# Second graph convolution: sum the rows first, multiply group by group in the sum, keep the result by columns

## The diff under test

In the dense stage the transposes and products for the second convolution, the table `rel`, and their copies and stores go; `sum1` is set to zero instead. The second sum gathers rows of `xl` itself. For each finished group it loads both the sums and `xl`, transposes both, multiplies both by the weights with the result by columns, adds the bias on ScalarE, takes the statistics from that, and stores it as `oT`. In routing, ScalarE applies norm and first relu to the columns in one operation for each half, TensorE transposes them back, and VectorE adds `xl` from PSUM; GpSimd's scale and shift go, and with them the spreading of scale and shift over the rows in the statistics.

```diff
+            "oT": dram("second_out_columns", (D, nodes)),
             "buf": dram("expert_rows", (E1 * P.slots, D + META)),
...
-                def store_products(g, j):
-                    apart(sp, pr_done, g * PER + (j + 1), S["started"])
-                    at = g * GRP + j * SUB
-                    to = slice(at, at + SUB) if isinstance(g, int) else bass.ds(at, SUB)
-                    sp.dma_start(M["rel"][to, :], pr[:, j % 2, 0:D]).then_inc(pr_out[j % 2], 16)
-                    sp.dma_start(M["sum1"][to, :], pr[:, j % 2, D:2 * D]).then_inc(pr_out[j % 2], 16)
+                def zero_sums(g):
+                    sp.dma_start(group_rows(M["sum1"], g), no_sums[:, :].unsqueeze(1).to_broadcast([SUB, PER, D])).then_inc(sum1_zeroed, 16)
...
-                def transpose_xl(g, k):
-                    if k == 0:
-                        pe.wait_ge(xl_done, g * PER + PER)
-                    else:
-                        pe.wait_ge(xlT_done, g * KD + 1)
-                    for j in range(PER):
-                        last = nc.tensor.transpose(mix_ps[:, j * SUB:(j + 1) * SUB], xl[:, j, k * 128:(k + 1) * 128], T["ident"][0:SUB, 0:SUB])
-                    last.then_inc(xlT_ps_done, 1)
-
-                def products(g, j):
-                    if j == 0:
-                        pe.wait_ge(xlT_done, g * KD + KD)
-                    else:
-                        pe.wait_ge(pr_done, g * PER + j)
-                    for k in range(KD):
-                        last = nc.tensor.matmul(mix_ps[0:SUB, :], xlT[:, k, j * SUB:(j + 1) * SUB], w_second[:, k, :], start=k == 0, stop=k == KD - 1)
-                    last.then_inc(pr_ps_done, 1)
-
-                def between(g, e, first):
-
-                    if e == 0:
-                        return
-                    if not first:
-                        if e == 2:
-                            transpose_xl(g - 1, 0)
-                        elif e == 3:
-                            transpose_xl(g - 1, 1)
-                        elif e >= 4:
-                            products(g - 1, e - 4)
...
-                def take_xlT(g, k):
-                    act.wait_ge(xlT_ps_done, g * KD + (k + 1))
-                    nc.scalar.activation(xlT[:, k, :], mix_ps[:, 0:GRP], ACT.Copy).then_inc(xlT_done, 1)
...
-                def take_products(g, j):
-                    dve.wait_ge(pr_ps_done, g * PER + (j + 1))
-
-                    dve.wait_ge(pr_out[j % 2], g * 64 + (j // 2) * 32)
-                    nc.vector.tensor_copy(pr[:, j % 2, 0:D], mix_ps[0:SUB, 0:D])
-                    nc.vector.tensor_tensor(pr[:, j % 2, D:2 * D], mix_ps[0:SUB, D:2 * D], b_rel[:, :], ALU.add).then_inc(pr_done, 1)
...
-                        nc.gpsimd.indirect_dma_start(out=rows[:, r, j, :], out_offset=None, in_=M["rel"],
+                        nc.gpsimd.indirect_dma_start(out=rows[:, r, j, :], out_offset=None, in_=M["xl"],
                                                      in_offset=bass.IndirectOffsetOnAxis(ap=index[:, r, j:j + 1], axis=0)).then_inc(half_in[r][j // HALF], 16)
...
-                def transpose_group(g):
-                    pe.wait_ge(o_in, g * 16 + 16)
-                    for k in range(KD):
-
-                        pe.wait_ge(stats_done, g * KD + (k + 1))
-                        for j in range(PER):
-                            last = nc.tensor.transpose(t_ps[k][:, j * SUB:(j + 1) * SUB], o[:, j, k * 128:(k + 1) * 128], T["ident"][0:SUB, 0:SUB])
-                        last.then_inc(t_done, 1)
-
-                all_turns(pe, sum_block, transpose_group)
+                def finish_group(g):
+                    pe.wait_ge(o_in, g * 32 + 32)
+                    for n, part in enumerate((o, xl)):
+                        for k in range(KD):
+                            pe.wait_ge(t_taken, g * (2 * KD) + (n * KD + k + 1))
+                            for j in range(PER):
+                                last = nc.tensor.transpose(t_ps[n][k][:, j * SUB:(j + 1) * SUB], part[:, j, k * 128:(k + 1) * 128], T["ident"][0:SUB, 0:SUB])
+                            last.then_inc(t_done, 1)
+                    pe.wait_ge(t_taken, g * (2 * KD) + 4 * KD)
+                    for m in range(KD):
+                        pe.wait_ge(out_taken, g * KD + (m + 1))
+                        for n in range(2):
+                            for k in range(KD):
+                                last = nc.tensor.matmul(out_ps[m][:, 0:GRP], w_second[:, k, n * D + m * 128:n * D + (m + 1) * 128], columns[n][:, k, :],
+                                                        start=n == 0 and k == 0, stop=n == 1 and k == KD - 1)
+                        last.then_inc(out_done, 1)
+                all_turns(pe, sum_block, finish_group)
...
-                    apart(act, t_done, g * KD, S["started"])
+                    apart(act, t_done, g * (2 * KD), S["started"])
                     act.dma_start(o[:, :, :], M["sum1"][bass.ds(g * GRP, GRP), :].rearrange("(j p) d -> p j d", p=SUB)).then_inc(o_in, 16)
+                    act.dma_start(xl[:, :, :], M["xl"][bass.ds(g * GRP, GRP), :].rearrange("(j p) d -> p j d", p=SUB)).then_inc(o_in, 16)
+                    for n in range(2):
+                        for k in range(KD):
+                            act.wait_ge(t_done, g * (2 * KD) + (n * KD + k + 1))
+                            nc.scalar.activation(columns[n][:, k, :], t_ps[n][k][:, 0:GRP], ACT.Copy).then_inc(t_taken, 1)
+                    apart(act, oT_out, g * 16, S["started"])
+                    apart(act, stats_done, g * KD, S["started"])
+                    for m in range(KD):
+                        act.wait_ge(out_done, g * KD + (m + 1))
+                        nc.scalar.activation(half(oT, g)[:, m, :], out_ps[m][:, 0:GRP], ACT.Identity, bias=b_rel[:, m:m + 1]).then_inc(out_taken, 1)
+                    apart(act, out_taken, g * KD + 2 * KD, S["started"])
+                    act.dma_start(M["oT"][:, bass.ds(g * GRP, GRP)].rearrange("(k p) n -> p k n", p=128), half(oT, g)).then_inc(oT_out, 16)
...
                 def take_stats(g):
                     for k in range(KD):
-                        apart(dve, t_done, g * KD + (k + 1), S["started"])
-                        nc.vector.bn_stats(col_stats[:, k, bass.ds(g * 6, 6)], t_ps[k][:, 0:GRP]).then_inc(stats_done, 1)
+                        apart(dve, out_taken, g * KD + (KD + k + 1), S["started"])
+                        nc.vector.bn_stats(col_stats[:, k, bass.ds(g * 6, 6)], half(oT, g)[:, k, :]).then_inc(stats_done, 1)
...
-                dve.wait_ge(set_up, 2)
-                for i in range(2):
-                    for k in range(KD):
-                        nc.vector.tensor_scalar(diag[:, i, k, :], T["ident"][:, :], both[:, i, k:k + 1], None, ALU.mult).then_inc(step, 1)
-                dve.wait_ge(spread, 1)
-                nc.vector.tensor_copy(T["scale"][:, :], b_ps[0][0:SUB, 0:D])
-                nc.vector.tensor_copy(T["shift"][:, :], b_ps[1][0:SUB, 0:D]).then_inc(spread_out, 1)
...
-                def scale(g):
-
-                    pool.wait_ge(o_in, g * LANDED + LANDED)
-                    nc.gpsimd.tensor_tensor(half(o, g), half(o, g), T["scale"][:, :].unsqueeze(1).to_broadcast([SUB, PER, D]), ALU.mult).then_inc(scaled, 1)
-                    apart(pool, scaled, g + 1, S["started"])
-                    nc.gpsimd.tensor_tensor(half(o, g), half(o, g), T["shift"][:, :].unsqueeze(1).to_broadcast([SUB, PER, D]), ALU.add).then_inc(shifted, 1)
...
-                scale(0)
-                scale(1)
-                with pool.Fori(2, G) as g:
-                    scale(g)
-                    send(g - 2)
-                send(G - 2)
-                send(G - 1)
+                with pool.Fori(0, G) as g:
+                    send(g)
...
+                def back(g):
+                    pe.wait_ge(relu_columns_done, g + 1)
+                    pe.wait_ge(relu_done, g)
+                    for j in range(PER):
+                        for k in range(KD):
+                            last = nc.tensor.transpose(u[:, j, k * 128:(k + 1) * 128], rT[:, k, :].rearrange("p (n j) -> p j n", j=PER)[:, j, :], T["ident"][:, :])
+                    last.then_inc(u_done, 1)
...
+                    if not final:
+                        back(g + 1)
...
+                def relu_columns(g):
+                    act.wait_ge(o_in, g * 16 + 16)
+                    act.wait_ge(u_done, g)
+                    for k in range(KD):
+                        last = nc.scalar.activation(rT[:, k, :], half(oT, g)[:, k, :], ACT.Relu, bias=T["affine"][:, 1, k:k + 1], scale=T["affine"][:, 0, k:k + 1])
+                    last.then_inc(relu_columns_done, 1)
...
-                with act.Fori(1, G) as g:
+                with act.Fori(1, G - 1) as g:
                     deviation(g)
                     exponents(g - 1)
+                    relu_columns(g + 1)
                     norm(g)
                     take_xnT(g)
```

(101 more changed lines are left out.)

24 lines of the change are left out of this document (5 added, 19 removed).

## The computation

```python
x = x + _L0_gnn_ref(_layernorm(x), ...)          # first convolution: top 32 of 256, summed over edges
x = x + _L0_ffn_ref(_layernorm(x)[None], ...)[0] # dense layer, 8 experts mixed by a softmax
# second convolution, on x_ = _layernorm(x), called x2_normed (xl) in the kernel
msg = x_[src] * edge_weight[:, None]
agg = jax.ops.segment_sum(msg, dst, num_segments=x_.shape[0])
out = agg @ W_rel.T + b_rel + x_ @ W_root.T
mean = out.mean(axis=0)
var = out.var(axis=0)
out = (out - mean) * jax.lax.rsqrt(var + EPS) * gamma + beta
out = jax.nn.relu(out)
out = jax.nn.relu(out + x_)
x = x + out
x = x + _L1_ffn_ref(_layernorm(x)[None], ...)[0] # routed experts, capacity 1.25
```

## Baseline

| | us |
|---|---|
| median of 3 runs | 6940.76 (6932.41 to 6950.28) |
| profiled execution | 6951.42 |
| its span | 6949.9 |

### One profiled run, no edit

One profiled execution on the slowest core, in us unless ns is written; L12 is line 12 of the kernel. 1 busy time (PEld: TensorE's weight loads), 2 busy tenths in 40 slices (PEclk: granted clock), 3 DMA queues, 4 the chain that ended last, 5 costly groups with the idle time before them and its releaser, 6 DMA issues. The chain is left out here.

```text
span 6949.9 us, 110296 instructions
## 1 busy us (share of the span) xinstructions
PE 5228.0 (75%) x24268; PEld 4115.9 (59%) x24269; DVE 3396.7 (49%) x9184; ACT 2052.2 (30%) x3664; POOL 4263.3 (61%) x4352
## 2 busy tenths in 40 slices
PE   7656989989989899989897555555555565345998
PEld 3324777777777777777776444444444344335998
DVE  7752545554554554545544233333333333786676
ACT  3321444344444444444433000000000000444665
POOL 3446656656566566566551777777777776664554
PEclk8767999999999999999998777778777877557999
DMA  3333434433434334334332444444444444653221
GB/s 134 127 112 92 104 98 102 106 100 100 105 97 106 98 100 106 97 99 106 100 93 80 137 146 145 138 145 146 143 143 142 143 143 128 165 156 109 72 66 40
DMA packets 455761, 793.90 MB, mean 114 GB/s; under 512 B 84517, under 2 KB 321511, under 8 KB 455572
## 3 DMA queue, kind: packets, MB, share of 16 engines
q0 software_dynamic: 212096, 505.03, 27.9%
q1 hardware_dynamic: 226242, 257.33, 11.7%
q10 hardware_dynamic: 17233, 29.84, 1.2%
HBM read 594.17 MB, written 199.97 MB: 114 GB/s over the span
## 5 line engine op out<-in xcount | busy, mean ns | idle before, releaser
L650 POOL DMA_INDIRECT b_rows<-kept_rows,b_index x1664 | 1723.4, 1036 | 1211.0 <-PE b_sum_ps L720 762.5
L1458 POOL DMA_INDIRECT c_rows<-rel_rows,c_index x1664 | 1578.3, 948 | 663.4 <-issue 489.2
L1483 PE MATMUL c_sum_ps<-c_rows,c_sel 128*128 128x256 f32 x3328 | 1186.8, 520 | 887.4 <-DMA c_rows<-rel_rows,c_index 738.9
L1483 PEld LDWEIGHTS c_sum_ps<-c_rows,c_sel 128*128 128x128 f32 x3328 | 827.2, 260 | 1239.6 <-issue 684.9
L720 PE MATMUL b_sum_ps<-b_rows,b_sel 128*128 128x257 f32 x3328 | 943.7, 429 | 295.8 <-DMA b_rows<-kept_rows,b_index 148.2
L720 PEld LDWEIGHTS b_sum_ps<-b_rows,b_sel 128*128 128x128 f32 x3328 | 665.5, 209 | 538.0 <-DMA b_rows<-kept_rows,b_index 237.9
L1146 ACT ACTIVATE b_h_part<-b_h_ps,b_shift,b_g 128x500 fp32r<-128x500 f32 x800 | 613.8, 767 | 1114.1 <-PE b_h_ps L974 1114.1
L1290 DVE TENSOR_TENSOR b_h_part<-b_h_full,b_h_part 128x500 fp32r<-128x500 f32 x800 | 531.6, 677 | 440.9 <-ACT b_h_full L1146 439.2
L1535 DVE TENSOR_TENSOR c_win<-c_sum_ps,c_so_far 128x256 f32<-128x256 f32 x208 | 88.2, 424 | 1302.0 <-PE c_sum_ps L1483 1272.4
L1006 PE MATMUL b_y_ps<-first_of_Wo,b_h_part 128*128 128x256 f32 x3200 | 656.7, 298 | 21.6 <-DVE b_h_part L1290 17.9
L1282 DVE SCALAR_TENSOR_TENSOR b_acc<-b_y_ps,b_gate,b_acc 125x256 f32 (+1 forms) x800 | 349.4, 479 | 643.0 <-PE b_y_ps L1006 641.8
(11 more groups left out here) (251 smaller groups left out, 8141.5 us busy)
## 6 DMA issues: line engine op xcount, KB each, us to landing
sum<-b_win POOLq DMA_DIRECT2D x208, 128.5 KB
b_rows<-kept_rows,b_index POOLq DMA_INDIRECT x1664, 2.8
c_rows<-rel_rows,c_index POOLq DMA_INDIRECT x1664, 2.8
c_so_far<-sum SPq DMA_DIRECT2D x208, 128.0 KB, 2.2
sum<-c_win SPq DMA_DIRECT2D x208, 128.0 KB
expert_rows<-c_zeros ACTq DMA_DIRECT2D x32, 520.0 KB, 9.3
f_w<-in_L_ffn_w POOLq DMA_DIRECT2D x16, 1024.0 KB, 8.4
f_rows<-expert_rows SPq DMA_DIRECT2D x49, 260.0 KB, 2.7
```

The lines of the kernel that those rows point to most:

```text
L650: nc.gpsimd.indirect_dma_start(out=rows[:, j, 0:D], out_offset=None, in_=table, in_offset=bass.IndirectOffsetOnAxis(ap=index[:, parity, j: ...
L1458: nc.gpsimd.indirect_dma_start(out=rows[:, r, j, :], out_offset=None, in_=M["rel"], in_offset=bass.IndirectOffsetOnAxis(ap=index[:, r, j:j ...
L1483: nc.tensor.matmul(sum_ps[:, r % 2, 0:D], sel[:, r % 2, j, :], rows[:, r, j, :], start=j == 0, stop=j == CH - 1).then_inc(rows_used, 1)
```

## Timing with the edit

The edit saved 1.1% of the run time.

The changed kernel took 6859.55 us (median of 4 runs, 6849.49 to 6873.4), the kernel before 6936.59 us (4 runs). The ratio is 0.9886 with a 95% interval of 0.9874 to 0.9899, so the change gains 77 us (1.1%). The profiled execution took 6873.4 us, its span is 6871.9 us.

The account below looks back on a forecast made before the run. Dense stage bound by TensorE, second sum by GpSimd's gathers, routing by sends and landings. 6941 - 165 (dense) + 35 (second sum) - 4 (statistics) - 45 (routing), about 6762 us; 8 times in 10 between 6680 and 6850 us.

Parts of the forecast that it names:

- how much of that work comes back: Dense stage: of about 217 us of TensorE work removed, about 150 us come back as gain.
- the stage's end: End of the dense stage: 15 us more gained, as the last group's transposes, products and stores go.
- the 67 us that it held back: Dense stage: removed work not counted as gain (about 217 us against 150), mainly because steps without a product wait for gathers.
- Second sum: Second sum: 15 to 19 us of new TensorE work per group is absorbed; only the end costs about 35 us more.
- The strongest way to a slower kernel: Second sum: waits for finished groups hold back gathers, 17 us in each of 25 groups, about 7150 us; chance of slower 0.05.
- Statistics: Statistics stage: loses 4 us of its time.
- Routing: Routing: GpSimd's scale and shift go, but only 1.8 us of 16.4 us a group is gained, 45 us in all.
- the loop of sends and landings: Routing: the row copy waits 4.71 us for the scattered rows of the group before; this loop stays after the change.

## Afterwards

### Why the prediction was wrong

The forecast was 6762 us (6680 to 6850) from 6941; measured were 6859.55 us from 6936.59. The direction was right, the gain 77 us instead of 179, and the time lies outside the range. Of the 101 us by which the gain fell short between the profiled executions (179 against 78), 77 were missed in the dense stage and 26 in routing; either alone would have left the time inside the range.

**The main cause of the gain: TensorE's work taken out of the dense stage.** With that work alone put back, its results unused, the changed kernel took 6929.8 us instead of 6859.6: 70 of the 77 us by the medians, 54 of 78 between the profiled executions.

**The step that failed: how much of that work comes back.** The forecast had about 217 us of work removed and 150 us gained, plus 15 at the stage's end. The trace shows 79 plus 9. Three things were wrong in it; what they cost overlaps in part and does not add up exactly.

- *The work was a little smaller.* 217 us was the sum of busy times, in which a product's record overlaps what follows. From start to start a product costs 1.71 us and a set of four transposes 0.43 us; 24 groups make 96 × 1.71 + 48 × 0.43 = 185 us, the last group being part of the tail.
- *The gathers took 81 us.* The forecast saw this mechanism, since edge sums waited for rows in steps without a product, and gave it the main part of the 67 us that it held back. With half the gathers of the dense stage left out of both kernels, the change was worth 160.1 us there instead of 78.6. Of the 81 us, 49 are idle time of TensorE and 32 are busy time that did not go: above all the sum's matmuls did not get shorter, where with half the gathers they did (935.3 to 943.2 us against 864.5 to 839.1).
- *The product at the group's end gave nothing back, and the forecast did not have it.* A group has eight steps, and behind the last one TensorE waits for VectorE's part of the hidden values. The last of the four products, 41 of the 185 us, stood in front of that wait; the 25 us that were still missing with half the gathers are no more than it. Without it the wait grew from 0.62 us to between 2.0 and 2.3 in each group, and then TensorE's clock fell in most. Windows of the changed kernel over the wait and behind it, in a group where the clock fell and in one where it did not (length, then busy times and PEclk, the share of full speed granted):

```profile
core 0: us, PE busy (x) PEld busy (x) DVE busy (x) ACT busy (x) POOL busy (x), PEclk, DMA share, GB/s
1989.50:1993.40 3.90, 1.78 (x14) 1.50 (x14) 1.89 (x4) 3.90 (x8) 3.30 (x3) 1.00 0.67 100
1993.40:1997.50 4.10, 4.10 (x23) 4.06 (x22) 1.72 (x5) 0.40 (x1) 0.98 (x2) 0.58 0.23 65
...
2483.40:2487.30 3.90, 1.75 (x14) 1.47 (x14) 1.85 (x3) 3.90 (x8) 3.29 (x3) 1.00 0.59 99
2487.30:2491.40 4.10, 3.60 (x26) 3.24 (x26) 2.62 (x6) 0.43 (x1) 1.01 (x2) 1.00 0.27 68
```

and of the kernel before at the place of the first:

```profile
2023.30:2027.00 3.70, 3.08 (x26) 2.80 (x25) 3.00 (x7) 2.73 (x6) 3.01 (x3) 1.00 0.39 107
```

  In the first group the clock behind the wait was for the larger part at the lower of its two levels (0.58 of full speed on average, against 1.00), and the output products took 4.5 us (1992.75 to 1997.20), in the kernel before 3.1 (2024.99 to 2028.08). The next sum hangs on them: VectorE adds them up and only then makes the selection matrix. From the product's place to that sum it took 16.0 to 16.1 us in the kernel before; in the changed kernel it took 17.0 to 17.4 us at the 16 group ends (of the 22 that can be compared) where the output products ran slower, and 15.7 to 15.8 at the 6 where they did not. So the fall of the clock costs some 1.4 us a time. Why it comes at one group's end and not at another, behind the same wait, is not shown. The Trainium skill, page "TensorE: Matmul & The Clock Gate", section "HAM oscillation — how this bites in real kernels", describes a pattern in which a wait between two tiles makes the next tile start at the lower clock. This trace agrees with it only in part: the clock fell at 16 of 22 group ends, and within the output products, not at their start. With one product of 1.71 us put back in the last step of each group, the waits for the hidden values fell from 57.4 to 21.1 us in all, 20 of the 22 group ends took 15.8 us, and the kernel took 6861.7 us: 41 us of TensorE work at no measurable price.

**Second sum: nearly right.** The forecast was 35 us more, all of it at the end, where two groups are finished one behind the other. Measured were 32: 26 from the last gather to the statistics, and 6 between first and last gather, where none was forecast. The end of the last group in the changed kernel, from the timeline:

```profile
5815.84 0.44 ACTq L1478 DMA_DIRECT2D second_out_columns<-c_out_columns  x1
...
5819.23 0.52 ACTq L1466 DMA_DIRECT2D c_group_normed<-x_normed  x1
...
5829.81 1.92 PE L1436 MATMUL c_t_ps<-identity,c_group_sums 125*128 125x125 f32 x8 [15.00 <-DMA c_group_normed<-x_normed]
...
5841.26 0.68 ACT L1476 ACTIVATE c_out_columns<-c_out_ps,c_b_rel 128x500 f32 x1 [2.63 <-PE c_out_ps L1443]
```

  ScalarE loads the last group only when it is through with the one before, and TensorE stands idle for 15 us. The strongest way to a slower kernel, that finishing a group holds back the gathers, did not happen: GpSimd waited 15.6 us in all for the sums.

**Statistics: right** (4 us less forecast; from the statistics' first operation to routing's first it took 7.2 us before and 3.5 after).

**Routing: the mechanism right, the size not.** The forecast was that the loop of sends and landings stays and that 45 us are gained; 19 were. In the kernel before, taking GpSimd's scale and shift away with nothing in their place shortened the stretch of sends only from 385.0 to 372.0 us. The changed kernel reached 363.4 us. A new chain stands beside the loop there: VectorE, idle 4.1 us a group, waits for relu columns that TensorE transposes back behind other work. Taking it away gained nothing: with these transposes moved ahead that wait went, a wait of 5.0 us for the landing of the scattered rows came in its place, and the kernel took 6855.9 us, no measurable gain. The loop's landing is not of fixed length: from the start of a group's last send to VectorE's release it took 8.3 us in the kernel before, 6.5 in the changed kernel and 8.5 with the transposes moved (medians over the groups).

### What to carry to other kernels

Work removed from a nearly full engine is worth what stands behind the next wait. For every place where such work is taken out, ask how long after it the engine waits for another; what stood right before a wait is free already, and an engine that waits there longer may also come back at a lower clock, as here at 16 of 22 group ends. Where a single-buffered gather runs beside the steps, the shorter step soon meets the gather's own period; leaving half the gathers out of both kernels shows what that took of the gain, here 81 us.

### What the runs showed of the hardware that was not expected

- A wait of 2.11 us in TensorE was followed by a stretch at a mean clock of 0.58, whereas with a wait of 0.62 us there the clock stayed at 1.00. The wait alone does not decide it: behind one of 2.15 us in another group of the same kernel the clock stayed at 1.00.
- In VectorE's dense loop no counted instruction ran for some 6.5 us where the loop turns to the next group, before the change (6.57) and after it (6.53). Timeline of the kernel before:

```profile
2028.21 0.88 DVE L1282 SCALAR_TENSOR_TENSOR b_acc<-b_y_ps,b_gate,b_acc 125x256 f32 x2 [0.53 <-PE b_y_ps L1006]
2035.65 0.17 DVE L754 COPY b_index<-src_of_edge  x1 [6.57 <-issue]
```

  The selection matrix of the next sum stands behind this gap, and TensorE waits for it (5 us a group in the changed kernel). The profile puts it down to issue; no run here tried to shorten it.
- The rows scattered in routing were seen as landed only 6.9 us after the last send's start (from 6013.66 to 6020.5 us, when VectorE was released). The Trainium skill, page "DMA: Bandwidth & Descriptors", section "Anatomy of one DMA — SWDGE (gpsimd) path", says that a transfer's fixed cost lies mostly in its completion and that a write to device memory can make it long; these transfers are such writes. The last landing that VectorE waited for, with no other load or store issued beside it, took 3.6 us, so what runs beside the transfers seems to lengthen it; no run here tried that alone.
